# First routing in another order, and the mixer's x projection in two products instead of three

## The chip, the cores and the metric

The kernel runs on one core of one Trainium2 chip. The core has TensorE (PE, matrix products), VectorE (DVE), ScalarE (ACT), GpSimd (POOL) and SyncE (SP), which here only issues transfers; each engine runs its own row of instructions in order, and semaphores tie the rows together. 16 DMA engines move data between HBM, the on-chip memory (SBUF) and back; results of TensorE lie in PSUM banks. The metric is the device time in microseconds (us) of one execution, the median of several. A kernel is compared with another in rounds on the same chip.

## What is computed

The reference is a block of three layers over x of shape (2, 4096, 512) in float32, that is 8192 tokens of 512 values:

```
x = x + 0.5 * moe(layernorm(x), gate_w, w_gate, w_up, w_down)
x = x + mixer(layernorm(x), W_in, conv_w, conv_b, W_x, W_dt, b_dt, W_out)
x = x + 0.5 * moe(layernorm(x), gate_w, w_gate, w_up, w_down)

def moe(h, ...):                    # 64 experts, top 8, 128 places in each expert
    probs = softmax(h @ gate_w.T)
    topk_p, topk_i = top_k(probs, 8);  topk_p = topk_p / sum(topk_p)
    # tokens take places in their experts in order of token; beyond 128 are dropped
    y = (silu(d @ w_gate.T) * (d @ w_up.T)) @ w_down.T      # d: the dispatched tokens
    return sum over the 8 experts of y * topk_p

def mixer(h, ...):                  # d_inner 1024, dt rank 32
    xs, z = split(h @ W_in.T)
    xc = silu(causal_conv(xs, conv_w, 4 taps) + conv_b)
    dt = (xc @ W_x.T)[..., :32]
    a  = softplus(dt @ W_dt.T + b_dt)
    return (xc * a * silu(z)) @ W_out.T
```

## The kernel before

The program runs in stages: the first routing (`first_routing`, up to 228 us of the profiled execution), the finding of places, the first experts (300 to 850 us), the mixer with the second routing inside it (894 to 2363 us), and the second experts. The change touches the first routing, the preparation of the mixer's weights, which runs inside the first routing, and two operations of the mixer.

Precision: a float32 factor of a product is split into a hi part, rounded to the type that TensorE takes at full speed (fp32r), and a lo part, the rest. A product is then three: hi·hi, hi·lo and lo·hi.

**First routing.** Tokens go through in groups of 512 (GT = 4 tiles of 128 tokens), NG = 8 groups in each of two buffers b, so 16 steps s = 2i + b. `run_passes` writes passes 0 and 7 out and has passes 1 to 6 in a loop; a last pass 8 drains what is left. What each engine does in a step is the function `body(s, i, b)` in its block, and its order is written by hand:
- SyncE (`one_pass(i)`, L325 to L339) takes two steps at a time: both x groups are stored from SBUF as x1 (L329), both chunks of w_in are loaded (`mixer_w.load`, L569), the next two x groups are loaded (L336, after the r_xn of the step and its store), and the counts of the pass before are stored (`store_counts`, L322).
- VectorE copies the logits of the step two behind, in the same buffer, out of PSUM (L359; a wait for `logits_done` at s − 1 means that s − 1 steps, 0 to s − 2, are done), puts mean and rstd in the table (L110, L111), finds the eight largest (`Router.pick`, L94 to L106: maximum, shift, MAX8, MATCH_REPLACE8, compare), then takes the statistics of the new group (L52 to L57, L368), and weighs the chosen (`weigh`, L116 to L122) when ScalarE's exponential is there.
- ScalarE: exponential (L383), wait for shift, normalised tiles r_xn (L398) and copies of turned tiles r_xt (L404) in turn, copy of the counts out of PSUM (`keep_counts`, L389), and last the hi part of the step's w_in chunk (`make_hi`, L573).
- TensorE: mask of the chosen (`count_mask`, L485), then turn (L431) and projection to logits (`tile_logits`, L475) of four tiles, with two PSUM banks for turns.
- GpSimd: rstd (L62, a power), shift = −mean · rstd (L451), store of the table (L455), and the lo part of the chunk (`make_lo`, L583), which waits for ScalarE's hi.

**Mixer weights** (`MixerWeights`). w_in has 16 chunks of 128x512 floats (256 KB), one in each step. The small W_x is split once, in step 0, into x_hi and x_lo, each with the 32 columns of dt repeated four times, so that a product with them has dt in four groups of 32 rows. W_dt stands in `dt_parts` in four groups, two hi and two lo.

**Mixer.** 16 steps of 512 tokens. A step has phase A (first half of w_in, chunks m = 0 to 7: in_proj, convolution on VectorE, silu on ScalarE, hi and lo of the result), phase B (second half, z) and phase C (dt to softplus, gating, router logits of the second routing, out_proj). `x_proj(s, m)` (L1474 to L1481) lags behind its chunk: m = 0 to 4 come in phase A, 5 to 7 in phase B. It adds three products into dt_ps: w_x_hi with xc hi, w_x_lo with xc hi, w_x_hi with xc lo. ScalarE copies dt_ps (L1352, rounded: hi in all four groups), and VectorE writes the lo part over groups 1 and 3 (L1235, 32 rows each, two instructions). One product of `dt_parts` of the weights with `dt_parts` of dt (L1506) then gives all of hi·hi, hi·lo, lo·hi and lo·lo. On VectorE, behind L1235, stand the statistics of the next group, the norm (L67), and the softplus pieces of phase C (L1182, L1189, L1193).

## Time and profile before

| | us |
|---|---|
| median of 3 runs | 3015.51 (3012.29 to 3026.41) |
| profiled execution | 3014.47 |
| its span | 3012.9 |
| TensorE busy in the span | 2701.2 (90%) |
| VectorE, ScalarE, GpSimd busy | 1588.9, 1042.6, 1331.8 |
| DMA engines' mean rate | 159 GB/s |

The profiled execution is 1.0 us under the median; between the span and its own time are 1.6 us ahead of the first and behind the last instruction. In the rows, times are microseconds from the start of the span. Engine names are PE, DVE, ACT, POOL, SP; PEclk and the granted clock are shares of 2.4 GHz that the throttle let TensorE have (0.50 is 1.2 GHz). "idle before <-X" is how long the engine stood idle ahead of a row and what released it.

### The profile page before, as it was taken

How to read it: one execution, taken by the hardware profiler on the slowest of the kernel's cores; microseconds unless marked ns; L12 is line 12 of the kernel's file. 1: busy time of each engine (PE TensorE's matmuls, PEld its weight loads, DVE VectorE, ACT ScalarE, POOL GpSimd, SP SyncE). 2: the span in 40 equal slices, each digit the busy share in tenths (PEclk: the TensorE clock that was granted, in tenths of full speed). 3: DMA queues.
4: the chain of work that ended last, by engine and by line, in shares of the span. 5: the costliest groups of instructions: out<-in, count | busy, mean ns of one | idle time of the engine just before them, and what ended most of it. 6: DMA issues, size and time to landing. Idle time of an engine off the chain costs nothing. (4 is left out here: it accounts for less than half of the span.)

```text
span 3012.9 us, 36172 instructions
## 1 busy us (share of the span) xinstructions
PE 2701.2 (90%) x11394; PEld 1915.2 (64%) x11394; DVE 1588.9 (53%) x2996; ACT 1042.6 (35%) x1926; POOL 1331.8 (44%) x1507
## 2 busy tenths in 40 slices
PE   6875999999949999899998999999999589999997
PEld 6763555555537777777777777777777455555554
DVE  5763222222236778877778777788777422212221
ACT  4440111111124545545455445454455111111111
POOL 2221454444515545445444454444454134444443
PEclk8556999999979999999999999999999689999999
DMA  6646999999920111001111011110010479999996
GB/s 221 204 144 213 331 343 329 321 322 337 302 70 1 43 46 44 33 16 46 47 44 47 4 45 46 44 47 16 32 46 32 140 250 333 328 310 332 336 332 184
DMA packets 146113, 479.16 MB, mean 159 GB/s; under 512 B 32672, under 2 KB 32928, under 8 KB 145728
## 3 DMA queue, kind: packets, MB, share of 16 engines
q1 hardware_dynamic: 102976, 368.14, 34.1%
q0 software_dynamic: 43008, 109.34, 13.9%
q8 instruction: 76, 1.25, 0.2%
q14 instruction: 53, 0.43, 0.0%
HBM read 384.85 MB, written 92.57 MB: 158 GB/s over the span
## 5 line engine op out<-in xcount | busy, mean ns | idle before, releaser
L1449 PE MATMUL c_chunk<-c_xt_hi,w_in_hi 128*128 128x512 f32 x1024 | 414.1, 404 | 11.8 <-issue 10.4
L1450 PE MATMUL c_chunk<-c_xt_lo,w_in_hi 128*128 128x512 f32 x1024 | 406.2, 397 | 0.0
L1451 PE MATMUL c_chunk<-c_xt_hi,w_in_lo 128*128 128x512 f32 x1024 | 405.9, 396 | 0.0
L1169 DVE SCALAR_TENSOR_TENSOR c_temp<-c_xs,c_taps,c_temp 128x512 f32<-128x512 f32 x384 | 375.3, 978 | 30.9 <-ACT c_temp L1335 8.3
L1399 POOL TENSOR_TENSOR c_half_lo<-c_gated,c_half_hi 128x512 fp32r<-128x512 f32 x128 | 200.5, 1566 | 265.0 <-ACT c_half_hi L1297 265.0
L1433 POOL TENSOR_TENSOR c_half_lo<-c_gated,c_half_hi 128x512 fp32r<-128x512 f32 x128 | 165.8, 1295 | 204.1 <-ACT c_half_hi L1305 204.1
L1449 PEld LDWEIGHTS c_chunk<-c_xt_hi,w_in_hi 128*128 128x128 f32 x1024 | 193.5, 189 | 59.4 <-issue 12.5
L1489 PE MATMUL c_out<-c_w_out_hi,c_half_hi 128*128 128x512 f32 x512 | 218.3, 426 | 12.1 <-ACT c_half_hi L1305 12.1
L1451 PEld LDWEIGHTS c_chunk<-c_xt_hi,w_in_lo 128*128 128x128 f32 x1024 | 193.3, 189 | 47.7
L1450 PEld LDWEIGHTS c_chunk<-c_xt_lo,w_in_hi 128*128 128x128 f32 x1024 | 193.8, 189 | 43.5
L1490 PE MATMUL c_out<-c_w_out_lo,c_half_hi 128*128 128x512 f32 x512 | 213.6, 417 | 0.0
L1423 POOL TENSOR_TENSOR c_gated<-c_gated,c_silu_z 128x512 f32<-128x512 f32 x128 | 168.5, 1330 | 91.2 <-ACT c_silu_z L1348 91.2
L897 PE MATMUL ma_gate<-ma_w,ma_xt 128*128 128x384 f32 x512 | 178.2, 492 | 1.5 <-ACT ma_xt L863 0.8
L897 PE MATMUL mb_gate<-mb_w,mb_xt 128*128 128x384 f32 x512 | 177.5, 490 | 1.5 <-ACT mb_xt L863 0.8
L934 PE MATMUL ma_down<-ma_w,ma_guT 128*128 128x512 f32 x384 | 177.2, 598 | 0.6 <-ACT ma_guT L878 0.6
L934 PE MATMUL mb_down<-mb_w,mb_guT 128*128 128x512 f32 x384 | 176.8, 597 | 0.6 <-ACT mb_guT L878 0.6
L897 PE MATMUL ma_up<-ma_w,ma_xt 128*128 128x384 f32 x512 | 175.7, 486 | 0.0
L897 PE MATMUL mb_up<-mb_w,mb_xt 128*128 128x384 f32 x512 | 175.7, 486 | 0.0
L1348 ACT ACTIVATE c_silu_z<-c_chunk 128x512 f32<-128x512 f32 x128 | 76.2, 596 | 246.7 <-PE c_chunk L1451 246.6
L897 PEld LDWEIGHTS ma_gate<-ma_w,ma_xt 128*128 128x128 f32 x512 | 98.4, 192 | 84.2 <-issue 34.1
L897 PEld LDWEIGHTS mb_gate<-mb_w,mb_xt 128*128 128x128 f32 x512 | 98.1, 192 | 83.5 <-issue 33.3
L1493 PE MATMUL c_out<-c_w_out_hi,c_half_lo 128*128 128x512 f32 x512 | 146.2, 410 | 0.0
(202 smaller groups left out, 5256.4 us busy)
## 6 DMA issues: line engine op xcount, KB each, us to landing
ma_w<-moe_w SPq DMA_DIRECT2D x192, 768.0 KB, 7.2
mb_w<-moe_w SPq DMA_DIRECT2D x192, 768.0 KB, 7.4
r_x<-x SPq DMA_DIRECT2D x16, 1024.0 KB, 5.9
x<-r_x SPq DMA_DIRECT2D x16, 1024.0 KB, 4.6
c_x<-x SPq DMA_DIRECT2D x16, 1024.0 KB, 5.6
x<-c_x POOLq DMA_DIRECT2D x16, 1024.0 KB, 4.8
out<-c_x POOLq DMA_DIRECT2D x16, 1024.0 KB, 4.8
w_stage<-w_in SPq DMA_DIRECT2D x16, 256.0 KB, 7.3
```

What stands on the lines that cost most here:

```text
L897: mm = pe.matmul(bank[:, :], XT[k % 2][:, c, :], w[:, at:at + IN], start=(c == 0), stop=(c == KD - 1))
L934: mm = pe.matmul(down_ps[k % 2][:, :], guT[k % 2][:, c, :], W[k][:, at:at + D], start=(c == 0), stop=(c == KI - 1))
L1169: conv = dve.scalar_tensor_tensor(out=t, in0=xs[m % 2][:, tap:tap + GW], scalar=taps[:, m, tap:tap + 1], in1=t, op0=ALU.mult, op1=ALU.add)
L1399: pool.tensor_tensor(half_lo[m % 2][:, :], gated[:, m, :], half_hi[m % 2][:, :], ALU.subtract).then_inc(xc_made, 1)
L1423: pool.tensor_tensor(gated[:, m, :], gated[:, m, :], silu_z[m % 2][:, :], ALU.mult)\
L1433: pool.tensor_tensor(half_lo[m % 2][:, :], gated[:, m, :], half_hi[m % 2][:, :], ALU.subtract).then_inc(y_parts_made, 1)
L1449: pe.matmul(bank, a[0], b[0], start=start, stop=False)
L1450: pe.matmul(bank, a[0], b[1], start=False, stop=False)
L1451: return pe.matmul(bank, a[1], b[0], start=False, stop=stop)
L1489: pe.matmul(out_ps[j][:, :], hi, w_out_hi[:, m, :], start=m == 0, stop=False)
L1490: pe.matmul(out_ps[j][:, :], hi, w_out_lo[:, m, :], start=False, stop=False)
L1493: mm = pe.matmul(out_ps[j][:, :], half_lo[m % 2][:, j * P:(j + 1) * P], w_out_hi[:, m, :], start=False, stop=m == MC - 1)
```

## The change

In the routing, each engine's row is written anew.
- VectorE: table entries first (one copy of mean and rstd from `kept`), then the statistics of the group of step s, then shift, choice, and the lo part of the weight chunk (was GpSimd's), then weigh. As before, the choice is that of the step two behind. The maximum and the shift read the logits in PSUM; there is no copy.
- ScalarE: `make_hi` comes first, then the exponential, the four r_xn and r_xt, and `keep_counts` ahead of the last r_xt.
- TensorE: four turn banks; the mask comes between the second projection and the fourth turn, and is that of the same choice.
- GpSimd: rstd, shift and the store of the table.
- SyncE: for each b in turn: chunk of w_in, x1 copied from x in memory (no longer from SBUF), load of the next x group, store of the counts.

In the mixer, W_x is put in two packs, `x_on_hi` (three groups hi, the fourth lo) and `x_on_lo` (three groups hi, the fourth 0), so that two products, one with xc hi and one with xc lo, give dt in which the groups hold: three times hi·hi + hi·lo of W_x hi, and once W_x lo. What was added over groups by `x_lo` is now a group of its own, which the product with `dt_parts` adds. Of the weights' `dt_parts` the third group alone is lo now, and VectorE makes the lo of dt in group 1 alone.

```diff
@@ Router: the shift is a function of its own and reads PSUM
-        dve.tensor_reduce(self.total[:, :], self.logits[:, :, :], AX.X, ALU.max)
+    def shift(self, dve, E, logits):
+        dve.tensor_reduce(self.total[:, :], logits.rearrange("p (j e) -> p j e", j=GT), AX.X, ALU.max)
...
@@ SyncE, one_pass(i)
-                for b in range(2):
-                    sp.wait_ge(x_in[b], i * 16 + 16)
-                    sp.dma_start(group(x1, b, i), X[b][:, :, :]).then_inc(x1_out[b], 16)
                 for b in range(2):
                     mixer_w.load(sp, i * 2 + b, b)
-                if not known(i) or i < NG - 1:
-                    for b in range(2):
+                    sp.dma_start(group(x1, b, i), group(x_rows, b, i)).then_inc(x1_out, 16)
+                    if not known(i) or i < NG - 1:
                         sp.wait_ge(xn_made, (i * 2 + b + 1) * GT)
-                        sp.wait_ge(x1_out[b], i * 16 + 16)
                         sp.dma_start(X[b][:, :, :], group(x_rows, b, i + 1)).then_inc(x_in[b], 16)
-                if not known(i) or i > 0:
-                    for b in range(2):
+                    if not known(i) or i > 0:
                         store_counts(i - 1, b)
@@ VectorE, body
                 if not early(s):
-                    dve.wait_ge(logits_done, s - 1)
-                    dve.tensor_copy(r.flat(r.logits), logit_ps[b][:, 0:GT * E])\
-                       .then_inc(logits_read, 1)
-                    dve.drain()
                     wait(dve, table_out[b], (i - 1) * 16)
-                    r.keep_stats(dve, E, mv[b], rstd[b])
-                    r.pick(dve, E).then_inc(chosen_made, 1)
+                    dve.tensor_copy(r.table[:, :, E:E + 2], kept[b][:, :, :])
                 if not over(s):
                     dve.wait_ge(x_in[b], i * 16 + 16)
...
+                if not early(s):
+                    dve.wait_ge(logits_done, s - 1)
+                    r.shift(dve, E, logit_ps[b][:, 0:GT * E]).then_inc(shifted_made, 1)
+                    dve.drain()
+                    r.pick(dve, E).then_inc(chosen_made, 1)
+                if not over(s):
+                    mixer_w.make_lo(dve, s, b)
+                dve.drain()
                 if not early(s):
                     dve.wait_ge(exp_made, s - 1)
                     r.weigh(dve, E).then_inc(table_made, 1)
@@ ScalarE, body
+                if not over(s):
+                    mixer_w.make_hi(act, s, i, b)
+                if not early(s):
+                    act.wait_ge(shifted_made, s - 1)
+                    act.activation(rt[b].flat(rt[b].expd), rt[b].flat(rt[b].shifted), ACT.Exp)\
+                       .then_inc(exp_made, 1)
+                if not over(s):
+                    act.wait_ge(shift_made, s + 1)
+                    normal(0)
+                    normal(1)
+                    copy_xt(0)
+                    normal(2)
+                    copy_xt(1)
+                    normal(3)
+                    copy_xt(2)
                 if not early(s):
                     keep_counts()
-                mixer_w.make_hi(act, s, i, b)
+                if not over(s):
+                    copy_xt(3)
@@ MixerWeights.make_hi, step 0
-            act.activation(self.four(self.x_hi), self.x_view(), ACT.Copy).then_inc(self.x_hi_made, 1)
+            three = self.x_view().broadcast_to([P, self.MC, 3, self.R])
+            act.activation(self.x_part(self.x_on_hi, 0, 3), three, ACT.Copy).then_inc(self.x_hi_made, 1)
+            act.activation(self.x_part(self.x_on_lo, 0, 3), three, ACT.Copy)
@@ Mixer, VectorE
-                    for c in (1, 3):
-                        rows = slice(c * R, (c + 1) * R)
-                        low = dve.tensor_tensor(dt_parts[rows, :], dt_ps[rows, :], dt_parts[rows, :],
-                                                ALU.subtract)
-                    low.then_inc(dt_made, 1)
+                    rows = slice(R, 2 * R)
+                    dve.tensor_tensor(dt_parts[rows, :], dt_ps[rows, :], dt_parts[rows, :], ALU.subtract)\
+                       .then_inc(dt_made, 1)
@@ Mixer, TensorE, x_proj
-                pe.matmul(dt_ps[:, :], wx[0], hi[:, :], start=m == 0, stop=False)
-                pe.matmul(dt_ps[:, :], wx[1], hi[:, :], start=False, stop=False)
+                pe.matmul(dt_ps[:, :], w_x_on_hi[:, m, :], half_hi[m % 2][:, :], start=m == 0, stop=False)
                 pe.wait_ge(xc_made, s * MC + m + 1)
-                pe.matmul(dt_ps[:, :], wx[0], lo[:, :], start=False, stop=m == MC - 1)\
+                pe.matmul(dt_ps[:, :], w_x_on_lo[:, m, :], half_lo[m % 2][:, :], start=False, stop=m == MC - 1)\
                     .then_inc(xp_done, 1)
```

ScalarE, the first step of pass 7 of the routing, which is written out, before (r_rt_expd is the exponential, w_in_hi the hi part of a weight chunk):

```order
L383 ACTIVATE r_rt_expd<-r_rt_shifted 128x256
L398 ACTIVATE r_xn<-r_x,r_shift,r_rstd 128x512 x2
L404 ACTIVATE r_xt<-r_turn 128x4x128
L398 ACTIVATE r_xn<-r_x,r_shift,r_rstd 128x512
L404 ACTIVATE r_xt<-r_turn 128x4x128
L398 ACTIVATE r_xn<-r_x,r_shift,r_rstd 128x512
L404 ACTIVATE r_xt<-r_turn 128x4x128 x2
L389 ACTIVATE r_cnt<-r_chosen 128x512
L573 ACTIVATE w_in_hi<-w_stage 128x512
```

and after, with line numbers of the new kernel:

```order
L592 ACTIVATE w_in_hi<-w_stage 128x512
L401 ACTIVATE r_rt_expd<-r_rt_shifted 128x256
L382 ACTIVATE r_xn<-r_x,r_shift,r_kept 128x512 x2
L388 ACTIVATE r_xt<-r_turn 128x4x128
L382 ACTIVATE r_xn<-r_x,r_shift,r_kept 128x512
L388 ACTIVATE r_xt<-r_turn 128x4x128
L382 ACTIVATE r_xn<-r_x,r_shift,r_kept 128x512
L388 ACTIVATE r_xt<-r_turn 128x4x128
L395 ACTIVATE r_cnt<-r_chosen 128x512
L388 ACTIVATE r_xt<-r_turn 128x4x128
```

The hi part went from the end of the row to its head, ahead of the exponential, and the counts copy now stands ahead of the last r_xt.

SyncE, in the loop body of the routing, before (from the weight chunks to the counts; [waits ...] is the semaphore that an instruction waits for):

```order
L569 ISA [waits r_w_lo_made]
L569 DMA w_stage0<-w_in 128x512
L569 ISA [waits r_w_lo_made]
L569 DMA w_stage1<-w_in 128x512
L334 REGISTER_ALU
L336 ISA [waits r_x1_out0,r_xn_made]
L336 DMA r_x0<-x 128x4x512
L334 ISA
L336 ISA [waits r_x1_out1,r_xn_made]
L336 DMA r_x1<-x 128x4x512
L322 ISA [waits r_counts_read0]
L322 DMA counts1<-r_cnt0 128x4x128
```

and after, where buffer 0 and the head of buffer 1 stand:

```order
L588 ISA [waits r_w_lo_made]
L588 DMA w_stage0<-w_in 128x512
L327 ISA
L327 DMA x1<-x 128x4x512
L329 ISA
L330 ISA [waits r_xn_made]
L330 DMA r_x0<-x 128x4x512
L321 ISA [waits r_counts_read0]
L321 DMA counts1<-r_cnt0 128x4x128
L588 ISA [waits r_w_lo_made]
L588 DMA w_stage1<-w_in 128x512
```

The load of w_stage now stands behind the wait for r_counts_read of the step before it, and the copy of x goes from memory to memory without a wait.

TensorE in the mixer, one x_proj with a neighbour on each side, before:

```order
L1450 MATMUL c_chunk<-c_xt_lo,w_in_hi 128x512
L1451 MATMUL c_chunk<-c_xt_hi,w_in_lo 128x512
L1477 MATMUL c_dt<-c_half_hi,w_x_hi 128x512
L1478 MATMUL c_dt<-c_half_hi,w_x_lo 128x512
L1480 MATMUL c_dt<-c_half_lo,w_x_hi 128x512
L1449 MATMUL c_chunk<-c_xt_hi,w_in_hi 128x512
L1450 MATMUL c_chunk<-c_xt_lo,w_in_hi 128x512
```

and after:

```order
L1473 MATMUL c_chunk<-c_xt_lo,w_in_hi 128x512
L1474 MATMUL c_chunk<-c_xt_hi,w_in_lo 128x512
L1499 MATMUL c_dt<-c_half_hi,w_x_on_hi 128x512
L1501 MATMUL c_dt<-c_half_lo,w_x_on_lo 128x512
L1472 MATMUL c_chunk<-c_xt_hi,w_in_hi 128x512
L1473 MATMUL c_chunk<-c_xt_lo,w_in_hi 128x512
```

One matmul of three is gone, and the two that are left read the two packs.

## Rows read from the trace of the kernel before

**Rows 1.** Busy time by stretch: length, busy us (instructions) by engine, PEclk, DMA share, GB/s.
```profile
0.00:228.00 228.00, 169.01 (x896) 159.21 (x896) 144.33 (x561) 107.58 (x179) 63.73 (x84) 0.63 0.59 188
...
894.00:2363.00 1469.00, 1365.48 (x6196) 1084.83 (x6194) 1147.65 (x1828) 735.20 (x1351) 708.99 (x522) 0.97 0.10 36
...
51.00:98.80 47.80, 39.98 (x201) 37.74 (x202) 34.86 (x140) 24.11 (x40) 12.88 (x15) 0.50 0.66 206
...
1501.50:1505.00 3.50, 3.14 (x7) 2.48 (x8) 3.47 (x4) 2.09 (x4) 3.10 (x3) 0.52 0.02 5
```

**Rows 2.** Timeline of ScalarE in the routing: start, us, engine, line, operation, tiles.
```profile
11.05 1.52 ACT L398 ACTIVATE r_xn<-r_x,r_shift,r_rstd 128x512 f32<-128x512 f32 x2 [8.84 <-POOL r_shift L451]
...
39.77 1.52 ACT L398 ACTIVATE r_xn<-r_x,r_shift,r_rstd 128x512 f32<-128x512 f32 x2 [4.24 <-POOL r_shift L451]
...
129.25 1.52 ACT L398 ACTIVATE r_xn<-r_x,r_shift,r_rstd 128x512 f32<-128x512 f32 x2 [2.77 <-POOL r_shift L451]
...
137.86 0.59 ACT L389 ACTIVATE r_cnt<-r_chosen 128x512 bf16<-128x512 f32 x1
...
138.34 0.63 ACT L573 ACTIVATE w_in_hi<-w_stage 128x512 f32 x1
...
138.85 0.42 ACT L383 ACTIVATE r_rt_expd<-r_rt_shifted 128x256 f32<-128x256 f32 x1
...
142.05 1.52 ACT L398 ACTIVATE r_xn<-r_x,r_shift,r_rstd 128x512 f32<-128x512 f32 x2 [2.78 <-POOL r_shift L451]
```

**Rows 3.** Timelines of TensorE, VectorE and GpSimd in the routing.
```profile
98.78 1.96 PE L475 MATMUL r_logit<-gate_sb,r_xt 128*128 128x64 f32 x16
...
136.27 1.06 PE L431 MATMUL r_turn<-ident,r_xn 128*128 128x128 f32 x4
...
137.12 3.52 PE L475 MATMUL r_logit<-gate_sb,r_xt 128*128 128x64 f32 x16
...
140.56 0.64 PE L485 MATMUL r_chosen<-mark_sums,r_rt_chosen 128*64 128x128 bf16 x8
...
139.30 1.41 DVE L116 TENSOR_TENSOR r_rt_expd<-r_rt_expd,r_rt_chosen 128x256 f32<-128x256 f32 x1 [2.72 <-ACT r_rt_expd L383]
...
139.18 1.25 POOL L583 TENSOR_TENSOR w_in_lo<-w_stage,w_in_hi 128x512 f32 x1 [8.56 <-ACT w_in_hi L573]
...
140.40 1.21 POOL L62 TENSOR_TENSOR r_rstd<-r_mv,minus_half 128x4 f32<-128x4 f32 x1
```

**Rows 4.** The dt tile of the mixer, by line: count, min/median/max ns, first to last start.
```profile
L1235 DVE TENSOR_TENSOR c_dt_parts<-c_dt,c_dt_parts x32: 683/690/698, 934.2 to 2314.9; 32x512 fp32r<-32x512 f32 x32
...
L1352 ACT ACTIVATE c_dt_parts<-c_dt x16: 592/592/592, 933.6 to 2313.6; 128x512 fp32r<-128x512 f32 x16
```

**Rows 5.** Timeline of TensorE in the mixer.
```profile
1460.95 0.66 PE L1455 MATMUL c_turn<-ident,c_xn 128*128 128x128 f32 x4 [1.71 <-ACT c_x2t L1287]
...
1479.60 0.39 PE L1480 MATMUL c_dt<-c_half_lo,w_x_hi 128*128 128x512 f32 x1
...
1479.83 0.39 PE L1449 MATMUL c_chunk<-c_xt_hi,w_in_hi 128*128 128x512 f32 x1
...
1500.47 0.50 PE L1506 MATMUL c_dt<-c_dt_parts,w_dt_parts 128*128 128x512 f32 x1 [1.54 <-DVE c_temp L1189]
```

**Rows 6.** Timeline of VectorE in the mixer.
```profile
1486.75 1.39 DVE L1235 TENSOR_TENSOR c_dt_parts<-c_dt,c_dt_parts 32x512 fp32r<-32x512 f32 x2 [12.13 <-ACT c_dt_parts L1352]
```

**Rows 7.** Timeline of SyncE in the routing: two DMA issues.
```profile
139.54 0.93 SPq L329 DMA_DIRECT2D x<-r_x  x2
```

**Rows 8.** Landing by source line: L322 (counts store), L336 (X load), L569 (weight chunk).
```profile
DMA to landing us min/median/max: 1.9/1.9/5.4
...
DMA to landing us min/median/max: 5.3/5.9/7.9
...
DMA to landing us min/median/max: 5.1/7.3/8.2
```

**Rows 9.** The page's second part: memory traffic in 40 slices of the span.
```profile
GB/s 221 204 144 213 331 343 329 321 322 337 302 70 1 43 46 44 33 16 46 47 44 47 4 45 46 44 47 16 32 46 32 140 250 333 328 310 332 336 332 184
```

More of the change, by code:

```diff
@@ L266, in first_routing @@
         rest = sb("rest", [P, PAIRS * P], BF16)
-        turn_ps = [psum(f"turn{n}") for n in range(2)]
+        turn_ps = [psum(f"turn{n}") for n in range(TURNS)]
         logit_ps = [psum(f"logit{b}") for b in range(2)]
@@ L272, in first_routing @@
         x_in = [sem(f"x_in{b}") for b in range(2)]
-        x1_out = [sem(f"x1_out{b}") for b in range(2)]
+        x1_out = sem("x1_out")
         constants_made = sem("constants_made")
@@ L380, in body, with normal, copy_xt @@
             def body(s, i, b):
-                if not early(s):
-                    act.wait_ge(chosen_made, s - 1)
-                    act.activation(rt[b].flat(rt[b].expd), rt[b].flat(rt[b].shifted), ACT.Exp)\
-                       .then_inc(exp_made, 1)
+                def normal(j):
+                    act.activation(XN[b][:, j, :], X[b][:, j, :], ACT.Identity,
+                                   bias=shift[b][:, j:j + 1], scale=kept[b][:, j, 1:2])\
+                       .then_inc(xn_made, 1)
+                def copy_xt(j):
+                    act.wait_ge(turned, s * GT + j + 1)
+                    act.activation(XT[b][:, :, j * P:(j + 1) * P],
+                                   turn_ps[j][:, :].rearrange("p (k t) -> p k t", k=KD),
+                                   ACT.Copy).then_inc(xt_made, 1)
                 def keep_counts():
@@ L417, in body, with turn_xn, project, mask @@
             def body(s, i, b):
-                if not early(s):
+                def turn_xn(j):
+                    pe.wait_ge(xn_made, s * GT + j + 1)
+                    for k in range(KD):
+                        mm = pe.transpose(turn_ps[j][:, k * P:(k + 1) * P],
+                                          XN[b][:, j, k * P:(k + 1) * P], ident[:, :])
+                    mm.then_inc(turned, 1)
+                def project(j):
+                    pe.wait_ge(xt_made, s * GT + j + 1)
+                    return tile_logits(pe, logit_ps[b], XT[b], gate_sb, KD, E, j)
+                def mask():
                     pe.wait_ge(chosen_made, s - 1)
@@ L423, in body @@
                 if over(s):
+                    mask()
                     return
-                for j in range(GT + 1):
-                    if j < GT:
-                        pe.wait_ge(xn_made, s * GT + j + 1)
-                        wait(pe, xt_made, s * GT + j - 1)
-                        for k in range(KD):
-                            mm = pe.transpose(turn_ps[j % 2][:, k * P:(k + 1) * P],
-                                              XN[b][:, j, k * P:(k + 1) * P], ident[:, :])
-                        mm.then_inc(turned, 1)
-                    if j == 1 and not early(s):
-                        pe.wait_ge(logits_read, s - 1)
-                    if j >= 1:
-                        pe.wait_ge(xt_made, s * GT + j)
-                        mm = tile_logits(pe, logit_ps[b], XT[b], gate_sb, KD, E, j - 1)
-                mm.then_inc(logits_done, 1)
+                turn_xn(0)
+                turn_xn(1)
+                if not early(s):
+                    pe.wait_ge(shifted_made, s - 1)
+                project(0)
+                turn_xn(2)
+                project(1)
+                if not early(s):
+                    mask()
+                turn_xn(3)
+                project(2)
+                project(3).then_inc(logits_done, 1)
             each(pe, body)
@@ L456, in body @@
                         .then_inc(table_out[b], 16)
-                if not over(s):
-                    mixer_w.make_lo(pool, s, b)
             each(pool, body)
@@ L967, in mixer @@
         w_in_hi, w_in_lo = mixer_w.in_hi, mixer_w.in_lo
-        w_x_hi, w_x_lo = mixer_w.x_hi, mixer_w.x_lo
+        w_x_on_hi, w_x_on_lo = mixer_w.x_on_hi, mixer_w.x_on_lo
         w_dt_parts = mixer_w.dt_parts
@@ L1264, in body @@
                         read_logits(s)
+                    dve.drain()
+                    router.shift(dve, E, router.flat(router.logits))
                     dve.drain()
```

71 lines of the change are left out of this document (32 added, 39 removed).

## The prediction

> **What bounds the kernel now.** I read the table by stage first [rows 1]: the first routing is 228 us with a granted clock of 0.63 and TensorE busy 169 us, the mixer 1469 us with a clock of 0.97 and TensorE busy 1365 us. The expert stages are not touched, and no buffer or load of theirs hangs on the code that moves. So the change is worth 16 routing steps and 16 mixer steps, each with its own limit. Call N the start of a routing step's first r_xn on ScalarE.
>
> In the routing the ScalarE rows of one step [rows 2] show a period of 142.05 − 129.25 = 12.80 us. The step's last rows are the counts copy, the hi part of a weight chunk and the exponential, and then ScalarE stands idle 2.78 us for r_shift. GpSimd's rows [rows 3] say why: it makes the lo part (1.25 us), then rstd (1.21 us), then the shift, all after ScalarE's hi. So the step is a ring over two engines: ScalarE's row, hi, GpSimd's lo, rstd and shift, and ScalarE again. TensorE does the step's work at a clock of 0.50 in 39.98 of 47.8 us [rows 1], and is not the limit but near it.
>
> In the mixer TensorE is the limit over most of a step. One step is 92.0 us (the 16 copies of dt run from 933.6 to 2313.6 us, 15 steps) [rows 4]. It waits at a few places, of which two matter: before the second turn of phase A, 1.71 us for c_x2t, and in phase C, 1.54 us for c_temp of VectorE [rows 5].
>
> **Mixer: the sum.** x_proj goes from three products to two: 128 matmuls fewer, 8 in each of 16 steps, with the start of the next one 0.233 us after this one's (1479.60 to 1479.83) [rows 5]. Five of the eight lie where TensorE does not wait for anybody (x_proj 3 to 7, the end of phase A and phase B): 5 × 0.233 = 1.17 us. The other three lie in phase A ahead of the second turn and its wait for c_x2t, which ScalarE copies behind its silu of a chunk that VectorE's convolution has just finished; there TensorE only waits longer. Worth 0.
>
> The low part of dt goes from two VectorE instructions of 0.69 us to one [rows 4]. The two start when ScalarE's copy of dt is done, after 12.13 us of idle, and the statistics, the norm, the bias on dt and c_temp stand behind them on VectorE, each waiting for nothing later than the one ahead and rstd [rows 6]; TensorE's wait of 1.54 us for c_temp in phase C is the end of that row. So 0.69 us comes off that wait, which leaves 0.85. What is late next there is c_half_hi of ScalarE, fed by the same chain, so I count the 0.69 in full.
>
> A step gains 1.17 + 0.70 = 1.87 us. Fourteen steps 26.2, the last step 1.17 (its phase C stands apart), the first about 1.4: **−28.8 us**. Bounds: 16 × 1.17 = −18.7 (the 0.69 given back to a wait that I do not see); and −40 if TensorE's shorter wait also spares seven of the low-clock stretches behind phase C: in 1501.5 to 1505.0 the granted clock is 0.52, the lower of the levels 1.2 and 2.4 GHz, just behind the waits of phase C [rows 1]. Such a stretch of 3.4 us does the work of 1.8 us, so each one costs about 1.6 us, and seven 11 us.
>
> **Routing: the sum.** The new ScalarE order is hi, exp, xn, … counts, last xt. rstd and shift no longer stand behind the hi part (the statistics come first on VectorE, the lo part is VectorE's), so the idle of 2.78 us goes. What takes its place is the load of the weight chunk. SyncE's row is now: chunk w(s), copy of x in memory, load of X (waits xn), store of counts(s−2), then w(s+1). The store waits for ScalarE's counts copy of step s, and the wait stands ahead of w(s+1), which ScalarE needs as its first thing of step s+1. Nothing is between them: this latency is bare. Step by step from N:
> - TensorE's order up to the second projection is the old one, and the mask stands where the third turn stood: 136.27 − 129.25 = 7.02 [rows 2, 3].
> - mask 0.64 [rows 3] and 0.04 to be seen, ScalarE's counts copy 0.59 [rows 2]: 8.30.
> - SyncE wakes (about 0.16, an estimate) and issues the store and w(s+1), 0.93 for two issues [rows 7]: 9.4.
> - w lands. The rows have 1.9 us for the store of counts (128 KB) and 5.3 at the least for the X load (1024 KB) [rows 8]. A line through both gives 1.9 + 3.4 × 128/896 = 2.4 for 256 KB. Taking the bytes off at the page's best rate, 343 GB/s [rows 9], gives 5.3 − 3.06 + 0.76 = 3.0. I take 2.9, nearer to the second, since it too is a load: 12.3.
> - hi and exp, start to start 0.51 and then 0.42 to the first xn [rows 2]: 13.25.
>
> Period 13.25 against 12.80: 0.45 × 13 steps (2 to 15) = **+5.9 us**. The bounds of the landing are 1.9 and 5.1; the latter is the least that w_stage took before, when it stood behind a store [rows 8]. They give periods of 12.25 and 15.45, −7 and +34 us. TensorE's work, 84% of 12.80 or 10.7 us a step [rows 1], lies under both. The start: w(0) must now land ahead of the first xn (N = 11.05 before) [rows 2]; it is issued earlier than before, and I reckon N(0) at about 16, but steps 0 and 1 together took 39.77 − 11.05 = 28.7 us before, where two of the new steps need under 25, so by step 2 it is level. Start and tail together: 0 ± 2.
>
> Edits at nothing: the copy of logits on VectorE goes and the shift reads PSUM, the lo part comes (between the 0.42 us that a short VectorE operation takes and the 1.41 us of row 139.30, which ran beside GpSimd's lo part); VectorE waits 2.72 us in a step for ScalarE's exp [rows 3], which covers either. Four turn banks only let turns start earlier. x_on_hi and x_on_lo are made once, some 1.6 us of ScalarE in step 0, in the time that N(0) has to spare. The copy in memory moves the bytes of the old store and load; it stands ahead of X and w on SyncE's queue, but 12 us ahead of the next w, so it delays w only if it takes over 12 us.
>
> The Trainium skill ("DMA: Bandwidth & Descriptors", Rules for kernel authors) says to issue a transfer early and wait for it late, so that its fixed setup lies beside work; this change does the opposite with w, and the sum above is that rule's price. The same page (Anatomy of one DMA) gives about 2.0 us and the bytes over 436 GB/s, so an estimate of 2.6 us for this chunk, which would make the period 12.95 and the whole −27; no row here shows a chunk of this size on an empty queue.
>
> **Sum.** −28.8 + 5.9 = −22.9. Profiled execution 3014.5 (span 3012.9): 3014.5 − 22.9 = 2991.6. The median of the runs is 1.0 higher, so **2992.6**. Its own range is 2980 to 3000. Half a percent, 15 us, is about what a measurement of this kernel can tell from no change.
>
> **Rivals.**
> 1. Slower side: the bare load. Every us that w lands later than 2.9 us costs 13 us. Break-even is 22.9/13 = 1.8 us later, a landing of 4.7 us. For it: before, w_stage never landed in under 5.1 us and took 7.3 in the median [rows 8]; the X load, issued at about N + 4.6 and 5.3 long, is still under way when w is issued at N + 9.4. Against: the old chunks stood behind a 1 MB store on the same queue, now only a 128 KB store is just ahead. At 5.1 the time is 2992.6 + 13 × 2.2 = 3021, at 7.3 it is 3050. Chance 0.15.
> 2. The mixer gives back: the second-turn wait grows from 1.71 to about 2.4 us because three x_proj end 0.23 us earlier each, and the clock falls once more in a step: 15 × 1.6 = 24 us. For it: behind phase C's waits, 1.54 us and smaller ones, the clock does fall [rows 1, 5]. Against: behind the 1.71 us wait it did not. 3017. Chance 0.12.
> 3. The routing at full clock. TensorE is busy 84% of 51.0 to 98.8 us and yet at 0.50 [rows 1], while in one stretch at full clock 16 projection matmuls took 1.96 us instead of 3.52 [rows 3]. If the denser order is granted full clock, some 6 of the 7.02 us ahead of the mask are turns and projections; by 1.96/3.52 they shrink to 3.4, which ScalarE's own rows stretch to about 4; the mask comes at N + 4.9, the period is 13.25 − 2.1 = 11.1, and 1.7 × 13 = 22 us are gained instead of 5.9 lost: 2965. The Trainium skill ("TensorE: Matmul & The Clock Gate", Part 1: The HAM clock gate) says that the clock follows how busy the engine has been; the rows show 0.50 at 84% busy, which speaks against it for this stage. TensorE's share even falls if the period grows. Chance 0.07.
> 4. Not as said: VectorE's 0.69 us is lost in another wait (14 × 0.69 = 9.7) and the chunk is late by a little, a landing of 3.5: 2992.6 + 9.7 + 7.8 = 3010. Chance 0.07.
>
> My forecast has 0.57, and 0.02 are left for a stall that I do not see. Faster than 3000.4: the forecast and rival 3, 0.64. Within 15 us: rival 2, rival 4 and 0.05 of rival 1, 0.24. Slower: 0.10 of rival 1 and the unforeseen, 0.12. The range, 2966 to 3021, takes in each bound of the sum by itself, the landing of 5.1 us among them; a part of rival 3 and rival 1's far end, 0.14 together, stay outside.
>
> **What would show it.** Routing: ScalarE's idle before r_xn <-r_shift gone, an idle before w_in_hi of about 3.9 us in its place, released by a DMA; the next first xn 13.25 us later; no weight subtraction on GpSimd ahead of rstd. Landing of w_stage 2.9 us; 5 or more is rival 1. Granted clock 0.50 in the routing, otherwise rival 3. Mixer: dt copies 90.1 us apart instead of 92.0; phase C's wait for c_temp 0.85 instead of 1.54; granted clock of the stage 0.97, and not 0.95 (rival 2). The forecast is wrong if the routing takes over 240 us or under 220, or if the mixer steps shorten by less than 1.2 us.

## The result, and the profile after

The changed kernel takes 2961.6 us (median of 4 runs, 2958.2 to 2973.8), the kernel before 3013.9 us on the same chip. The ratio is 0.983, 95% interval 0.981 to 0.986: 43 to 58 us less, where the prediction said 23 less and its range ended at 2966. The profiled execution has a span of 2959.3 us against 3012.9, that is 53.6 us less.

First the part that the sum dwelt on, the routing. ScalarE's timeline of one step of the changed kernel (start, duration, engine, line, operation, tiles, count, idle before and its releaser), to be held against [rows 2]:

```profile
132.08 1.50 ACT L382 ACTIVATE r_xn<-r_x,r_shift,r_kept 128x512 f32<-128x512 f32 x2
...
139.84 0.60 ACT L395 ACTIVATE r_cnt<-r_chosen 128x512 bf16<-128x512 f32 x1 [1.58 <-PE r_chosen L501]
...
140.88 0.60 ACT L388 ACTIVATE r_xt<-r_turn 128x512 f32<-128x512 f32 x1 [0.44 <-PE r_turn L427]
...
144.39 0.63 ACT L592 ACTIVATE w_in_hi<-w_stage 128x512 f32 x1 [2.91 <-DMA w_stage<-w_in]
...
144.92 0.40 ACT L401 ACTIVATE r_rt_expd<-r_rt_shifted 128x256 f32<-128x256 f32 x1
...
145.23 0.80 ACT L382 ACTIVATE r_xn<-r_x,r_shift,r_kept 128x512 f32<-128x512 f32 x1
```

The step is 145.23 − 132.08 = 13.15 us, where [rows 2] have 12.80. The idle of 2.78 us for r_shift is gone, and an idle for the weight chunk stands in its place, as the sum had it. It is 2.91 us and not the "about 3.9" of the prediction's signs, because the last r_xt, copied behind the counts, fills a part of that time; the period does not change by it. The same step on TensorE and SyncE:

```profile
139.16 0.64 PE L501 MATMUL r_chosen<-mark_sums,r_rt_chosen 128*64 128x128 bf16 x8
...
140.63 3.51 PE L491 MATMUL r_logit<-gate_sb,r_xt 128*128 128x64 f32 x16
...
140.60 0.40 SPq L321 DMA_DIRECT2D counts<-r_cnt  x1
...
141.53 0.34 SPq L588 DMA_DIRECT2D w_stage<-w_in  x1
```

And the landing of the chunks, over all 16 (line L588):

```profile
DMA to landing us min/median/max: 2.7/3.1/6.3
```

The mask stands at 132.08 + 7.08, the chunk is issued at 132.08 + 9.45 and lands in 3.1 us in the median, 2.7 at the least; the sum had 7.02, 9.4 and 2.9. The projection row of [rows 3] is still the measure of the clock: 16 projection matmuls take 3.51 us here, 3.52 there, so this is the lower of the two levels, 1.2 GHz.

Then the mixer. The 16 copies of dt and the low part of dt, columns as in [rows 4]:

```profile
L1375 ACT ACTIVATE c_dt_parts<-c_dt x16: 592/592/593, 932.6 to 2266.1; 128x512 fp32r<-128x512 f32 x16
...
L1257 DVE TENSOR_TENSOR c_dt_parts<-c_dt,c_dt_parts x16: 683/684/684, 933.2 to 2266.7; 32x512 fp32r<-32x512 f32 x16
```

Three groups of TensorE in the mixer (line, out<-in, shape, count | busy us, mean ns | idle before and its releaser), of the changed kernel:

```profile
L1527 PE MATMUL c_dt<-c_dt_parts,w_dt_parts 128*128 128x512 f32 x48 | 22.1, 461 | 13.2 <-DVE c_temp L1212 13.2
...
L1511 PE MATMUL c_out<-c_w_out_lo,c_half_hi 128*128 128x512 f32 x512 | 208.4, 407 | 0.0
...
L1501 PE MATMUL c_dt<-c_half_lo,w_x_on_lo 128*128 128x512 f32 x128 | 54.3, 424 | 20.5 <-POOL c_half_lo L1422 20.5
```

and of the kernel before:

```profile
L1506 PE MATMUL c_dt<-c_dt_parts,w_dt_parts 128*128 128x512 f32 x48 | 23.5, 489 | 26.6 <-DVE c_temp L1189 26.6
...
L1490 PE MATMUL c_out<-c_w_out_lo,c_half_hi 128*128 128x512 f32 x512 | 213.6, 417 | 0.0
...
L1480 PE MATMUL c_dt<-c_half_lo,w_x_hi 128*128 128x512 f32 x128 | 53.0, 414 | 12.0 <-POOL c_half_lo L1399 11.3
```

The steps are (2266.1 − 932.6)/15 = 88.9 us instead of the 92.0 of [rows 4]. The wait for c_temp in phase C falls from 26.6 to 13.2 us in all. And out_proj's matmuls, which nothing touched, are shorter in the mean, 407 ns instead of 417: they run less often at the lower clock. This last one was only a bound in the sum.

By stages, in us, from the ends and starts of the stages in the timelines, two traces of each kernel (the second ones are among the experiments; the last 8.7 us of each trace, behind the second experts' last store, are left out):

| | routing to its last result | to the first expert | first experts | mixer | places | second experts |
|---|---|---|---|---|---|---|
| before | 224.7, 224.8 | 51.5, 50.4 | 599.9, 600.3 | 1497.9, 1500.3 | 54.0, 54.2 | 576.1, 573.5 |
| changed | 228.4, 230.9 | 51.5, 51.4 | 597.2, 595.1 | 1449.6, 1448.8 | 54.1, 53.3 | 569.8, 569.0 |
| difference of the means | +4.9 | +0.5 | −4.0 | −49.9 | −0.4 | −5.4 |

The routing's cost in its own stretch is nearly the forecast one (+5.9 was said). The mixer gave 50 us instead of 28.8. Nine more are in the expert stages, which no line of the change touches.

### The profile page after: what moved, and what is told of

It is laid out like the page before. It is cut to its first block and busy times, and to the rows that moved or that the text cites. A ratio compares the mean times of both kernels' runs of the same rounds, so it can differ in the third digit from the quotient of the medians.

```text
span 2959.3 us, 35826 instructions
## 1 busy us (share of the span) xinstructions
PE 2672.1 (90%) x11266; PEld 1895.9 (64%) x11266; DVE 1561.3 (53%) x2967; ACT 1044.8 (35%) x1927; POOL 1303.2 (44%) x1489
## 5 line engine op out<-in xcount | busy, mean ns | idle before, releaser
L1510 PE MATMUL c_out<-c_w_out_hi,c_half_hi 128*128 128x512 f32 x512 | 211.2, 412 | 13.5 <-ACT c_half_hi L1328 13.5
```

Of the source, the lines that this page charges most:

```text
L1510: pe.matmul(out_ps[j][:, :], hi, w_out_hi[:, m, :], start=m == 0, stop=False)
```

## The experiments

Two theories of the mixer stood against each other. A: the parts of the sum are all there is, 1.17 us of matmuls and 0.69 us of VectorE in a step. B: a shorter wait of TensorE in phase C also keeps its clock up behind it, so each edit is worth more than its own time.

| kernel | median, us | before on that chip | ratio, 95% |
|---|---|---|---|
| mixer_alone | 2954.8 | 3011.3 | 0.981 (0.979 to 0.983) |
| one_low | 2982.8 | 3011.3 | 0.990 (0.988 to 0.993) |
| two_products_two_low | 2978.9 | 3011.3 | 0.989 (0.987 to 0.991) |
| early_w | 2921.6 | 3011.3 | 0.971 (0.969 to 0.974) |
| fill_c_temp | 2983.5 | 3012.9 | 0.990 (0.989 to 0.992) |
| fill_half_hi | 2999.6 | 3012.9 | 0.995 (0.993 to 0.997) |
| early_w_filled | 2911.4 | 3012.9 | 0.966 (0.965 to 0.968) |
| routing_alone | 3008.6 | 3012.9 | 0.998 (0.996 to 0.999) |
| after_fill | 2959.3 | 3009.2 | 0.984 (0.982 to 0.986) |
| routing_third | 3010.0 | 3011.2 | 1.000 (0.999 to 1.001) |
| routing_pad | 3012.5 | 3011.2 | 1.000 (0.999 to 1.001) |

before_again (3013.8), routing_again (3004.3) and after_again (2958.9) were single executions for a second trace.

**mixer_alone.** The mixer's and MixerWeights' hunks of the diff on the old routing.

> The kernel before with the new mixer part only: two products in x_proj, the two packs of W_x, one low part of dt; the routing is the old one. The profiled executions differ by 3.7 us in the routing (later), 48.3 us between the start and the end of the mixer (earlier) and 8.6 us in the two expert stages (earlier), which nothing touched. Theory A (the mixer's own steps carry it): steps of the mixer 88.9 us instead of 92.1, the total 48 us under the kernel before, about 2966. Theory B (the new routing shifts something that the mixer gains from, or the expert stages carry part of it for good): steps as my sum had them, 90.2 us, total about 2985 to 2990.

56.6 us less, and (2264.9 − 930.9)/15 = 88.9 us a step. The mixer's own edits carry all of it, without the new routing. Theory A of that text holds in its steps, though the total is 11 us under the 2966 that it named, and my sum for the mixer falls.

```profile
L1353 ACT ACTIVATE c_dt_parts<-c_dt x16: 591/591/592, 930.9 to 2264.9; 128x512 fp32r<-128x512 f32 x16
```

**one_low.** One half of the mixer's edit: the VectorE operation alone (the diff in part; the fourth group of W_dt is also made 0, which leaves out the product of the two lo parts).

```diff
-                    for c in (1, 3):
-                        rows = slice(c * R, (c + 1) * R)
-                        low = dve.tensor_tensor(dt_parts[rows, :], dt_ps[rows, :], dt_parts[rows, :],
-                                                ALU.subtract)
-                    low.then_inc(dt_made, 1)
+                    rows = slice(R, 2 * R)
+                    dve.tensor_tensor(dt_parts[rows, :], dt_ps[rows, :], dt_parts[rows, :], ALU.subtract)\
+                       .then_inc(dt_made, 1)
```

> The kernel before with only the low part of dt in one VectorE operation instead of two (W_dt's fourth group is 0, which leaves out lo times lo of dt and W_dt); x_proj keeps its three products. Theory A (only the chain on VectorE): the wait for c_temp in phase C falls from 1.59 to 0.9 us, 0.69 us in 14 steps, 10 us in all: about 3004. Theory B (shorter waits in phase C also spare stretches at the lower clock behind them): the time from the first to the last hi product of out_proj falls from 25.6 to 24.5 us in the mean, in all 1.8 us a step: about 2988.

**two_products_two_low.** The other half: the packs and the two products of the changed kernel, and VectorE's operation made twice (the diff in part; the first goes into a spare tile).

```diff
+                    dve.tensor_tensor(dt_spare[rows, :], dt_ps[rows, :], dt_parts[rows, :], ALU.subtract)
                     dve.tensor_tensor(dt_parts[rows, :], dt_ps[rows, :], dt_parts[rows, :], ALU.subtract)\
                        .then_inc(dt_made, 1)
```

> The kernel before with x_proj in two products, but with the low operation of VectorE made twice (the first into a spare tile), so that VectorE's row is as long as before. Theory A (only the products): 5 x 0.233 us in 16 steps, 18.7 us: about 2995; wait for c_temp stays 1.6 us and the lower clock behind it stays. Theory B (the products carry the clock's part too, since phase C starts earlier): 2.3 us a step or more, about 2978.

29 and 32 us less in the medians, three times and nearly twice what each was to be worth by itself (9.7 and 18.7). The group of dt_proj that waits for c_temp (columns as above), of one_low and then of two_products_two_low:

```profile
L1506 PE MATMUL c_dt<-c_dt_parts,w_dt_parts 128*128 128x512 f32 x48 | 22.1, 459 | 12.7 <-DVE c_temp L1191 12.7
```
```profile
L1507 PE MATMUL c_dt<-c_dt_parts,w_dt_parts 128*128 128x512 f32 x48 | 22.5, 469 | 25.0 <-DVE c_temp L1193 25.0
```

And the copies of dt, in the same order:

```profile
L1352 ACT ACTIVATE c_dt_parts<-c_dt x16: 591/591/591, 933.5 to 2292.6; 128x512 fp32r<-128x512 f32 x16
```
```profile
L1355 ACT ACTIVATE c_dt_parts<-c_dt x16: 592/592/593, 928.9 to 2285.9; 128x512 fp32r<-128x512 f32 x16
```

The wait halves in the first and stays in the second, as both theories say. The steps are 90.6 and 90.5 us, so 1.4 and 1.5 under the 92.0 of before, and not 0.69 and 1.17. Over 15 steps that is 21 and 22 us; the rest of the medians' 29 and 32 is not in the steps, and what it is was not found. To see where the steps gain, I split the mean of 14 of them (us). The start is VectorE's first convolution of a step, the other marks are on TensorE; "to the fourth" ends at the dt_proj that waits for c_temp, "out_proj" runs from its first to its last product of two hi parts, and "low" is how many 3.4 us stretches at the lower clock begin in phase C, per step (one of 6.8 us counts as two):

| | start to second turn | to x_proj 3 | to first dt_proj | to the fourth | to out_proj | out_proj | rest | low |
|---|---|---|---|---|---|---|---|---|
| before | 22.36 | 3.30 | 26.78 | 9.42 | 1.39 | 25.56 | 3.28 | 1.7 |
| one_low | 22.15 | 3.30 | 26.78 | 8.51 | 1.39 | 25.21 | 3.40 | 1.1 |
| two_products_two_low | 22.32 | 3.41 | 25.61 | 9.32 | 1.38 | 25.25 | 3.26 | 1.3 |
| changed | 22.13 | 3.30 | 25.61 | 8.54 | 1.39 | 24.59 | 3.32 | 0.7 |
| fill_c_temp | 22.35 | 3.41 | 26.78 | 9.45 | 1.39 | 23.61 | 3.30 | 0.1 |

The products' 1.17 us (third column) and the chain's share (0.91, fourth column) are each where the sum put them. The share is 0.2 us more than the operation that went, because VectorE's norm behind it is also shorter, here in one step of before and in one of one_low:

```profile
1492.48 5.04 DVE L67 TENSOR_SCALAR c_xn<-c_x,c_mv,c_rstd 128x512 f32<-128x512 f32 x4 [1.14 <-POOL c_rstd L62]
```
```profile
1481.27 4.82 DVE L67 TENSOR_SCALAR c_xn<-c_x,c_mv,c_rstd 128x512 f32<-128x512 f32 x4 [1.14 <-POOL c_rstd L62]
```

Its mean is 5.0 us in five traces with two low operations and 4.8 in five with one; why is open. Beside the two terms stands a fall of 0.3 us in out_proj by each alone and of 1.0 us by both, and it goes with the number of low stretches. That the products alone bring 0.3 us of it, with the wait for c_temp as long as before, no run explains.

**fill_c_temp.** The sharpest test of theory B: no work is taken away, the wait alone is, and matmuls that nobody needs stand in its place.

```diff
                     pe.wait_ge(x2t_made, s * KD)
+                    for _ in range(6 if not over(s) else 0):
+                        pe.matmul(turn_ps[:, :], w_dt_parts[:, 0:P], dt_parts[:, :], start=True, stop=True)
                     logits(pe, turn_ps, x2t, gate_sb, KD, E).then_inc(logits_done, 1)
```

> The kernel before with more work: ahead of the router logits of phase C TensorE makes six matmuls (128x512, into the logits' bank, which the first logits then overwrite), 6 x 0.233 = 1.4 us, which is about the wait of 1.59 us for c_temp that follows. Nothing else changes, VectorE's chain is as long as before. Theory B (the wait itself is what lets the clock fall behind it): the wait for c_temp shrinks to 0.2 us, the time from the first to the last hi product of out_proj falls from 25.6 us to about 24.5, the step from 92.1 to 91.0, total about 2996, although 96 matmuls are added. Theory A (the clock's fall has to do with something else, or phase C only shifts): 3011, or slower by up to 1.4 x 15 = 20 us if the logits are needed earlier than I read.

29 us less, with 90 matmuls more. Theory B is right, and more than right: it said 15. TensorE in phase C of one step (timeline):

```profile
1486.45 3.68 PE L475 MATMUL c_turn<-gate_sb,c_x2t 128*128 128x64 f32 x32
...
1490.33 0.50 PE L1506 MATMUL c_dt<-c_dt_parts,w_dt_parts 128*128 128x512 f32 x1 [0.20 <-DVE c_temp L1189]
...
1491.72 0.51 PE L1489 MATMUL c_out<-c_w_out_hi,c_half_hi 128*128 128x512 f32 x1 [0.88 <-ACT c_half_hi L1305]
```

and the granted clock of the mixer's steps (columns as in [rows 1]), of this kernel and then of before:

```profile
960.00:2323.00 1363.00, 1291.89 (x6021) 1029.97 (x6019) 1079.32 (x1746) 698.44 (x1282) 671.65 (x494) 1.00 0.11 38
```
```profile
960.00:2350.00 1390.00, 1302.56 (x5937) 1035.73 (x5936) 1093.39 (x1748) 699.85 (x1284) 673.83 (x496) 0.97 0.11 37
```

The wait for c_temp is 0.20 us, the 0.88 us for c_half_hi is as it was, and out_proj runs at full clock; in [rows 1] the same place had 0.52. VectorE's chain is as long as before (fourth column of the table), so the gain is the clock's alone. The fill can't tell the shorter wait from the work put in its place; one_low shortens the same wait without any added work, and its low stretches become fewer too, from 1.7 to 1.1 a step.

**fill_half_hi.** The same at the next wait of phase C, the one for c_half_hi at the head of out_proj.

```diff
-                pe.wait_ge(y_hi_made, s * MC + m + 1)
                 if m == 0:
                     wait(pe, x2_made, s)
+                    for _ in range(4):
+                        pe.matmul(out_ps[0][:, :], w_dt_parts[:, 0:P], dt_parts[:, :], start=True, stop=True)
+                pe.wait_ge(y_hi_made, s * MC + m + 1)
```

> The kernel before with four matmuls (128x512, 0.93 us, overwritten by the first product of out_proj) where TensorE waits 1.16 us for c_half_hi at the head of out_proj. Theory B (waits let the clock fall): out_proj's 25.6 us fall to about 24.5 here too, total about 2996. If only the longest wait counts (1.59 us for c_temp, untouched here): 3011, no change.

13 us less: this wait counts too. The wait for c_temp is untouched in it (26.7 us in all). How much this wait holds by itself is not shown: in the steps where the clock had fallen already, the four fills take longer than the wait, and out_proj begins up to 2.3 us behind the fourth dt_proj instead of 1.39 (1.87 in the mean).

**after_fill.** Two of fill_c_temp's matmuls in the changed kernel.

> The changed kernel with two matmuls (128x512, overwritten) ahead of phase C's logits, where the wait for c_temp is 0.66 us. Theory B (a wait of this size still lets the clock fall): the 0.71 low-clock stretches a step in phase C shrink to 0.3, 0.5 to 1.0 us a step, total 8 to 14 us under the changed kernel, 2948 to 2954. If only waits above some 0.7 us count: no change, 2961.

2959.3 against 2961.6: no difference that can be measured (0.984 against 0.983). Low stretches in phase C go from 0.7 to 0.5 a step. Filling a wait of 0.64 us brings little, so the change has already taken most of what this wait held.

**early_w.** Is the bare load what sets the routing's new period?

```diff
                 for b in range(2):
-                    mixer_w.load(sp, i * 2 + b, b)
+                    if not known(i) or i < NG - 1 or b == 0:
+                        mixer_w.load(sp, i * 2 + b + 1, 1 - b)
...
+            mixer_w.load(sp, 0, 0)
             run_passes(sp, NG, one_pass)
```

> The changed kernel, but SyncE issues each weight chunk one step ahead (chunk s+1 ahead of the x load and of the counts store of step s), so that its landing is not bare between two steps. Theory A (the bare load sets the period of 13.2 us): the idle of 2.9 us before the hi part goes, and the next limit is TensorE's own 11.2 us of work at the lower clock: period 11.2, 2.0 x 13 = 26 us less in the routing, total about 2935. Theory B (another wait stands right behind, or the load lands late whenever it is issued): period stays above 12.8, total 2955 to 2962. Theory C (with no wait left TensorE is granted the full clock): period under 10.5, total under 2925.

2921.6, 40 us under the changed kernel. ScalarE's rows between two steps, and TensorE's last group of a step and the first ones of the next two (timelines):

```profile
116.41 0.60 ACT L390 ACTIVATE r_xt<-r_turn 128x512 f32<-128x512 f32 x1 [0.44 <-PE r_turn L429]
...
116.90 0.63 ACT L594 ACTIVATE w_in_hi<-w_stage 128x512 f32 x1
...
117.44 0.40 ACT L403 ACTIVATE r_rt_expd<-r_rt_shifted 128x256 f32<-128x256 f32 x1
...
116.16 3.51 PE L493 MATMUL r_logit<-gate_sb,r_xt 128*128 128x64 f32 x16
...
119.47 1.92 PE L429 MATMUL r_turn<-ident,r_xn 128*128 128x128 f32 x8
...
130.42 0.85 PE L429 MATMUL r_turn<-ident,r_xn 128*128 128x128 f32 x3
```

and one stretch with its granted clock (columns as in [rows 1]):

```profile
75.00:96.00 21.00, 20.37 (x105) 19.20 (x106) 18.18 (x79) 12.96 (x23) 4.04 (x6) 0.50 0.87 262
```

There is no idle ahead of w_in_hi, and TensorE's rows stand without a gap: the step is 130.42 − 119.47 = 10.95 us, where 11.2 was said. Seven of the fifteen periods are so, at a granted clock of 0.50 although TensorE is busy 97% of the stretch. Four are 8.2 to 8.9 us, beside the two stretches of 13.7 us at full clock that the trace has in the routing, and the other four 9.5 to 10.1. The four short ones give about 10 of the 14 us beyond theory A (26 said, 40 measured): a piece of theory C.

**early_w_filled.** early_w with two matmuls ahead of the logits and four at the head of out_proj.

> The version with the weight chunk loaded one step ahead (2921.6), with both fills: two matmuls ahead of the logits of phase C (the wait for c_temp is 0.66 us there) and four at the head of out_proj. Theory B: the 0.64 low-clock stretches a step in phase C vanish, 24.5 us from the first to the last hi product of out_proj become 23.5, 1.0 x 15 = 15 us less: about 2907. Theory A: 2921, no change.

2911.4, the fastest kernel of this study, 101.5 us under the kernel before and 50 under the changed one. No low stretch is left in phase C; out_proj takes 23.5 us. The two fills were not tried one by one here; the one ahead of the logits brought nothing measurable in after_fill.

**routing_alone.** The routing's half of the diff with the old mixer.

> The changed kernel with the mixer's part undone (three products, two low operations, the old packs): the new routing alone. My sum: period 13.2 instead of 12.8 us, 4 to 6 us slower than before in all, about 3016, and mixer steps of 92.1 us. Rival: the routing gives the mixer or the experts something, since the two medians leave 8 us more than the routing's and the mixer's stretches hold: then 3000 to 3008.

3008.6 (0.998, 0.996 to 0.999): 4 us faster, where my sum has 6 slower. To tell scatter from a real gift to the other stages, each kernel was traced once more.

> The kernel before once more, for a second trace on the chip that runs the next ones. The new routing alone ran 4 us under the kernel before in the medians, though its own stretch of the trace is 3 us longer. Theory S (scatter of the expert stages between executions): the second expert stage, 576 us from its first x matmul to its last store in the first trace, is here anywhere in 567 to 579. Theory G (the new routing gives the untouched stages something): here it is 575 to 577 again.

> The new routing alone once more, for a second trace. Theory S: routing stretch 227 to 229 us against 224 to 225, mixer steps 92 us as before, the second expert stage anywhere in 567 to 579. Theory G: the second expert stage 573 to 574 again, and the first one shorter too.

> The changed kernel once more, for a second trace. Mixer steps 88.9 us in the mean and the routing 228 us if these belong to the kernel; the second expert stage 570 us in the first trace, which scatters by Theory S.

The stages of the new routing alone, first and second trace: routing 227.4 and 230.4, first experts 599.4 and 598.3, mixer 1496.0 and 1492.9, second experts 573.7 and 567.6 us. The routing's own stretch is 3 to 6 us longer each time, as the sum says. The mixer is 4.6 us shorter in the mean, although its code is that of before, and 3 of them are ahead of the second turn, which comes at 22.2 us in the steps where before has it at 22.7. The second expert stage scatters between 567 and 579 us over all the traces of this study, whichever kernel. One difference in the mixer looked like more than scatter: TensorE's waits put down to issue (line waited for: us in all, times, longest), of before, and the same for VectorE:

```profile
PE c_chunk L1449 <- issue: 10.4, 5, 2.3
...
DVE c_x L1212 <- issue: 13.2, 5, 2.8
...
DVE c_temp L1169 <- issue: 2.6, 6, 0.5
```

With the new routing TensorE's row is absent and VectorE's last one is 0.5 us, once, although the mixer's code is the same; short waits of the same kind, 1.8 us in six, are in the router's operations instead. The mixer's loop begins two instructions earlier on TensorE in that kernel, so I moved it back.

```diff
+            for _ in range(2):
+                pe.transpose(turn_ps[:, 0:P], ident[:, :], ident[:, :])
             for k in range(KD):
                 turn_xt(0, k)
```

> The new routing alone, timed again as the partner of the next run. Theory L (layout: TensorE's loop of the mixer begins two instructions earlier than in the kernel before, and the instruction fetch at its head, 10.4 us of idle put down to issue in the kernel before, is gone): 3004 to 3009, no issue idle on TensorE, 31 packets on the instruction queue. Theory N (noise between chips): 3012 to 3018, as my sum has it.

> The new routing alone with two tiny transposes more on TensorE ahead of the mixer's first turn (0.2 us in all, overwritten), so that the mixer's loop begins at the same instruction number as in the kernel before. Theory L: the idle by issue at the loop's head (5 times 2.1 us) and the 76 packets of the instruction queue come back, and the time rises by 3 to 8 us over routing_third, to 3011 to 3016. Theory L with no price: the idle comes back but the time stays (VectorE's own 2.6 us at its loop's head lie beside it). Theory N: nothing changes in the trace.

3010.0 and 3012.5, both 1.000 (0.999 to 1.001) to the kernel before, and the idle did not come back. Theory L falls; what makes an engine wait for its instructions in one kernel and not in the other stays open. In two series the routing alone is 4 us and 1 us faster than before in the medians (in the second the interval holds no change), and not 6 slower.

## Why the prediction was wrong

**Routing, +5.9: right in its place.** Each step of the sum came within 0.2 us (mask, issue, landing), the periods of the first trace are 12.9 to 13.6 us with a mean of 13.25, which was said, and the stretch is 4.9 us longer. Rival 1, the late landing, did not come: the median chunk took 3.1 us, the slowest 6.3. Rivals 3 and 4 did not come either: the projections run at the lower clock as before, and VectorE's 0.69 us was gained in full. But in the medians the routing alone costs nothing. In the traces about 3 us come back ahead of the mixer's second turn; the rest is in the mixer and, within their scatter, in the expert stages. Why the turn is earlier is open. The 2.6 us that the prediction worked out for the chunk go by the Trainium skill's fit of 2.0 us and the bytes over 436 GB/s ("DMA: Bandwidth & Descriptors", Anatomy of one DMA), which is given for transfers that GpSimd issues. SyncE issues this one, and it landed in 2.7 us at the least.

**Mixer, −28.8: the term that failed.** The mechanism was right for the two parts of the sum, and each sat where it was said (1.17 said and 1.17 measured; 0.70 said and 0.88 to 0.91). The failed step is the clock behind phase C. The sum has nothing for it; it stands as a bound alone, "−40 if TensorE's shorter wait also spares seven of the low-clock stretches", 11 us. Measured are 14 us: the changed kernel has 0.7 low stretches a step in phase C instead of 1.7, some 14 fewer in all, and out_proj is 1.0 us a step shorter. The price of 1.6 us for a stretch holds where one lies wholly in out_proj (25.1 us with it, 23.5 without, in the changed kernel); in before, stretches reach into the waits of phase C and cost less. fill_c_temp shows that the wait for c_temp carries the clock's fall with the products as before; two_products_two_low shows that the products bring 0.3 us of the gain without that wait.

The other 0.23 us a step, 3 us in all, are ahead of the second turn, where I had put 0. In the kernel before, that turn comes at 22.7 us instead of 22.1 in six steps, each behind a wait of 0.44 us of VectorE for an instruction in the convolution, and the changed kernel has that wait once. It needs none of the mixer's edits: routing_alone, with the old mixer, has the turn at 22.2 us and the wait once. In one_low the same six waits stand 0.8 us later in the step and the turn is at 22.15 in the mean, so where they fall matters; it was not tried by itself.

**Expert stages: not in the sum.** Some 9 us in the two traces, of which the runs can't say more than that such stages differ by up to 12 us between kernels that are the same there.

**The rivals.** Rival 2 had the clock's direction wrong over the whole step. The wait for c_x2t does not grow (1.5 us at most, where before has 1.71), but TensorE waits more in phase A ahead of it (c_half_lo: 20.5 us, where before had 11.3), and low stretches do come there, 0.6 a step. They cost next to nothing: with one ahead of the second turn or without, that turn comes at 22.1 to 22.2 us behind VectorE's first convolution. I had priced a low stretch by what TensorE loses, without asking whether anybody waits for TensorE there. It is the same question that should have raised the chance of the −40 end: in out_proj TensorE sets the pace.

**Sum.** 23 said, 52 measured, 29 too few: the clock 14, phase A 3, the chain's part larger by 3 (VectorE's shorter norm), the expert stages 9, whose cause no run shows.

## What to carry to other kernels

A wait of TensorE can cost more than its own length: here the lower clock also took from the work behind it. Where TensorE set the pace behind the wait, the edit that shortened it by 0.9 us was worth 1.4 us a step, and overwritten matmuls in the wait were worth 29 us. Where VectorE set the pace, the same fall of the clock was nearly free. And if a load is the first thing that a step needs, issue it a step ahead: the order of SyncE's row cost 43 us in the routing's stretch (228.4 us, and 185.0 in the one trace of early_w), more than the 40 us that the rest of the new routing saves (224.7 before).

## What the runs showed of the hardware

- Six idle-filling matmuls of 0.233 us in a wait of 1.54 us made the kernel 29 us faster. Four in a wait of 0.88 us made it 13 us faster, two in one of 0.64 us nothing that can be measured.
- In early_w the granted clock is 0.50 from 75 to 96 us while TensorE is busy 20.37 of 21.0 us, 97%, with turns and projections. The Trainium skill ("TensorE: Matmul & The Clock Gate", Part 1: The HAM clock gate) says that the clock follows how busy the engine has been; the fills in the mixer agree with that, this stretch does not, if busy is read as the busy share of the profile.
- A granted clock of 1.00 in a view can mean that the trace has no record there. The first trace of the changed kernel gives 1.00 for the routing and its second 0.59, with the same 3.5 us for 16 projection matmuls; its clock records begin at 284.6 us, those of the second at 35.9 us (columns as in [rows 1], first and second trace). The records behind [rows 1] begin at 47.6 us, and 16 projections at 32.91 us took 3.51 us, so its 0.63 for the first 228 us is too high.

```profile
0.00:228.00 228.00, 178.89 (x896) 166.85 (x896) 135.87 (x547) 109.72 (x180) 34.44 (x65) 1.00 0.62 187
```
```profile
0.00:228.00 228.00, 176.74 (x888) 165.00 (x888) 133.78 (x539) 109.13 (x179) 34.44 (x65) 0.59 0.64 187
```

- VectorE waits 2.6 us for an instruction at the head of the mixer's loop each time it comes round (5 times 2.64 us in the row above; the five waits are in all the traces of which VectorE's waits were read). Whether the kernel would be faster without them was not tried.
